# A language-model tower with routed experts: expert chunks of finished segments placed among the turns of later rounds

### What does this kernel compute?

```python
def reference(x, ...):
    h = _L0_tok_ref(x, ...)                       # 4 layers: linear attention and a 128-512-128 MLP, layer norms
    h = h + _L0_attn_ref(_layernorm(h), ...)      # gated linear attention over each sequence
    h = h + _L0_ffn_ref(_layernorm(h), ...)       # the switch layer
    return h

def _L0_ffn_ref(x, switch_w, switch_b, expert_w, expert_b):      # x: 16384 rows of 128
    probs = softmax(xf @ switch_w.T + switch_b)
    route_probs, routes = probs.max(-1), probs.argmax(-1)
    oh = one_hot(routes, 16)
    pos = take_along_axis(cumsum(oh, axis=0), routes[:, None], axis=1)[:, 0] - 1
    capacity = int(1.2 * N / 16)                                  # 1228; keep = pos < capacity
    y = einsum("ecd,efd->ecf", buf, expert_w) + expert_b          # buf: the kept rows of each expert
    return where(keep, gathered, xf) * route_probs
```

### What was edited?

The rounds are cut into three segments: rounds 0 to 5 (18 tiles), 6 to 8 (9 tiles), 9 and 10 (5 tiles). Within each expert, every segment's rows now begin at a multiple of 128 slots, and there are 1,536 slots per expert. At a segment's end VectorE computes a table with the first row and the expert number of each chunk; SyncE stores it to DRAM, loads it back as one row and reads it into registers. With them it loads, for a group of four chunks, four times the rows, the expert's weights and the bias broadcast to all partitions: 12 transfers for a group.

There are 22, 13 and 9 groups in the three segments. An `x` in `TURNS` marks a place for a group: the 22 groups of segment 0 go among the turns of rounds 7 to 9, the 13 of segment 1 among those of rounds 10 and 11 (round 11 is what streams 1 and 2 have left), and the 9 of segment 2 come after all turns. A group is four transposes into one bank, one copy of 128x512, four products, and on VectorE four normalizations, four operations that put bias and residual in the output buffer, and four that add the product. The second product for the bias is gone. The order strings of all engines, the bank numbers and the points at which streams 1 and 2 are cut over the rounds are new.

```diff
-CHUNKS = 10
+CHUNKS = 12
 SLOTS = CHUNKS * P
+SEGMENTS = [(6, 7, 10), (9, 10, 12), (11, None, None)]
+PART = 4
+XSLOTS = 8
 FAR = 1.0e6
...
     "pool": (
-        "cacccceeeaaaaed"),
+        "axxcxcccxxxexxbaeaeaaed"),
 }
...
+def parts(k, tiles):
+    return -(-(tiles * SEQS + E - 1) // PART)
...
+def chunk_steps(engine, n, ahead):
+    if engine in ("act", "pool"):
+        return [(1, g) for g in range(n)]
+    if not ahead:
+        return [(part, g) for g in range(n) for part in (1, 2)]
+    order = [(1, 0)]
+    for g in range(n):
+        if g + 1 < n:
+            order.append((1, g + 1))
+        order.append((2, g))
+    return order
+def due_chunks(engine, it, at, groups):
+    halves = 1 if engine in ("act", "pool") else 2
+    place, half = at // halves, at % halves
+    for k, (_, first, end) in enumerate(SEGMENTS):
+        if first is None or not first <= it < end:
+            continue
+        n, total = (it - first) * XSLOTS + place, (end - first) * XSLOTS
+        begin, stop = -(-n * groups[k] // total), -(-(n + 1) * groups[k] // total)
+        if begin == stop:
+            continue
+        todo = chunk_steps(engine, groups[k], False)
+        if halves == 1:
+            chosen = todo[begin:stop]
+        elif half == 0:
+            chosen = todo[2 * begin:2 * begin + 1]
+        else:
+            chosen = todo[2 * begin + 1:2 * stop]
+        for part, g in chosen:
+            yield part, k, g
...
+            if turn == "x":
+                for part, k, g in due_chunks(engine, it, at, groups):
+                    chunk(part, k, g, at)
+                at += 1
+            elif turn in runs:
                 next(runs[turn])
         for run in runs.values():
             assert next(run, "end") == "end"
+    for k, (_, first, end) in enumerate(SEGMENTS):
+        if first is None:
+            for part, g in chunk_steps(engine, groups[k], True):
+                chunk(part, k, g, None)
...
+            def chunk_table(k):
                 for s in range(STREAMS):
-                    tile_out(it, s)
-            for s in range(LAST):
-                tile_out(ROUNDS - 1, s)
+                    rounds = ends[k] if s < LAST else min(ends[k], ROUNDS - 1)
+                    sp.wait_ge(row_out[s], 16 * SEQS * rounds)
+                sp.wait_ge(seg_done, k + 1)
+                sp.dma_start(table_dram, table[:]).then_inc(table_out, 16)
+                sp.wait_ge(table_out, 16 * (k + 1))
+                sp.dma_start(table_row[:], table_dram.rearrange("p c -> (p c)").unsqueeze(0)).then_inc(table_in, 16)
+                sp.wait_ge(table_in, 16 * (k + 1))
+            def load_chunks(k, g):
+                if g == 0:
+                    chunk_table(k)
+                n = BEGIN[k] + g
+                if n >= 2:
+                    sp.wait_ge(f_o, n - 1)
+                for c in range(PART):
+                    j = 2 * (g * PART + c)
+                    row = sp.value_load(table_row[0:1, j:j + 1], min_val=0, max_val=E * SLOTS)
+                    e = sp.value_load(table_row[0:1, j + 1:j + 2], min_val=0, max_val=E - 1)
+                    sp.dma_start(xin[n % 2][:, c, :], slots_dram[bass.ds(row, P), :]).then_inc(f_in[n % 2], 16)
+                    sp.dma_start(win[n % 2][:, c, :], ew[:, bass.ds(e, 1), :].rearrange("p a d -> p (a d)")) \
+                        .then_inc(f_in[n % 2], 16)
+                    sp.dma_start(bin_[n % 2][:, c, :], eb[bass.ds(e, 1), :].to_broadcast([P, D])) \
+                        .then_inc(f_in[n % 2], 16)
+            loaded = [0] * len(SEGMENTS)
+            def load_ahead(it, place):
+                for k, (_, first, end) in enumerate(SEGMENTS):
+                    if first is not None and first <= it < end:
+                        n, total = (it - first) * XSLOTS + place + 2, (end - first) * XSLOTS
+                        until = min(-(-n * GROUPS[k] // total), GROUPS[k])
+                        for g in range(loaded[k], until):
+                            load_chunks(k, g)
+                        loaded[k] = max(loaded[k], until)
...
+            for k, (_, first, end) in enumerate(SEGMENTS):
+                if first is None:
+                    for g in range(GROUPS[k]):
+                        load_chunks(k, g)
...
+            def chunk(part, k, g, at):
+                n = BEGIN[k] + g
+                b = CHUNK_BANK[n][part - 1]
+                if part == 1:
+                    b = psum.hold_for_chunks(pe, b, f_xT, n + 1)
+                    pe.wait_ge(f_xf, n + 1)
+                    for c in range(PART):
+                        mm = pe.transpose(b[:, c * P:(c + 1) * P], xfn[:, c, :], ident[:])
+                    mm.then_inc(f_tr, 1)
+                else:
+                    b = psum.hold_for_chunks(pe, b, f_o, n + 1)
+                    pe.wait_ge(f_xT, n + 1)
+                    for c in range(PART):
+                        mm = pe.matmul(b[:, c * D:(c + 1) * D], xfT[:, c * P:(c + 1) * P], win[n % 2][:, c, :],
+                                       start=True, stop=True)
+                    mm.then_inc(f_y, 1)
+            take_turns("pe", stage, chunk, ROUNDS, LAST, GROUPS)
...
+            def chunk(part, k, g, at):
+                n = BEGIN[k] + g
+                act.wait_ge(f_tr, n + 1)
+                if n:
+                    act.wait_ge(f_y, n)
+                act.activation(xfT[:], banks[CHUNK_BANK[n][0]][:], ACT.Copy).then_inc(f_xT, 1)
+            take_turns("act", stage, chunk, ROUNDS, LAST, GROUPS)
...
+                for k, n in enumerate(tiles):
+                    if it * STREAMS + s + 1 == sum(tiles[:k + 1]):
+                        segment_end(k, before[:, 0 if s == STREAMS - 1 else (s + 1) * SEQS, :])
+                yield
+            def segment_end(k, total):
+                n = k * SEG
+                def after(i):
+                    dve.wait_ge(seg, n + i)
+                dve.tensor_scalar(capped[:], total, float(CAP), None, ALU.min).then_inc(seg, 1)
+                after(1)
...
+                after(7)
+                dve.tensor_tensor_scan(cum[:], onesf[:, 0:E], seg_r[:], 0.0, ALU.mult, ALU.add).then_inc(seg, 1)
+                after(8)
+                dve.tensor_tensor(cumex[:], cum[:], seg_r[:], ALU.subtract).then_inc(seg, 1)
+                dve.tensor_scalar(le[:], cum[:], chunk_row[:], None, ALU.is_le).then_inc(seg, 1)
+                after(9)
+                dve.tensor_scalar(lo_[:], cumex[:], chunk_row[:], None, ALU.is_le).then_inc(seg, 1)
+                dve.tensor_tensor(key[:], first_row[:], cumex[:], ALU.subtract).then_inc(seg, 1)
...
+                after(22)
+                dve.tensor_scalar(table[:, 0:1], found[:, 3:4], float(E * SLOTS), None, ALU.min).then_inc(seg_done, 1)
+                dve.tensor_tensor(first_row[:], first_row[:], seg_r[:], ALU.add).then_inc(seg, 1)
...
+            def chunk(part, k, g, at):
+                n = BEGIN[k] + g
+                b = n % 2
+                if part == 1:
+                    dve.wait_ge(f_in[b], 16 * 3 * PART * (n // 2 + 1))
+                    if n:
+                        dve.wait_ge(f_tr, n)
+                    for c in range(PART):
+                        mean, rstd = xin[b][:, c, D:D + 1], xin[b][:, c, D + 1:D + 2]
+                        last = dve.tensor_scalar(xfn[:, c, :], xin[b][:, c, 0:D], mean, rstd, ALU.subtract, ALU.mult)
+                    last.then_inc(f_xf, 1)
+                    if n >= 2:
+                        dve.wait_ge(f_out[b], 16 * PART * (n // 2))
+                    dve.tensor_copy(idp[b][:], xin[b][:, :, D + 3])
+                    for c in range(PART):
+                        last = dve.scalar_tensor_tensor(out=yo[b][:, c, :], in0=bin_[b][:, c, :],
+                                                        scalar=xin[b][:, c, D + 2:D + 3], in1=xin[b][:, c, 0:D],
+                                                        op0=ALU.mult, op1=ALU.add)
+                    last.then_inc(f_yo, 1)
+                else:
+                    dve.wait_ge(f_yo, n + 1)
+                    dve.wait_ge(f_y, n + 1)
+                    for c in range(PART):
+                        last = dve.scalar_tensor_tensor(
+                            out=yo[b][:, c, :], in0=banks[CHUNK_BANK[n][1]][:, c * D:(c + 1) * D],
+                            scalar=xin[b][:, c, D + 2:D + 3], in1=yo[b][:, c, :], op0=ALU.mult, op1=ALU.add)
+                    last.then_inc(f_o, 1)
+            take_turns("dve", stage, chunk, ROUNDS, LAST, GROUPS)
...
+            def chunk(part, k, g, at):
+                n = BEGIN[k] + g
+                if g == 0:
+                    for s in range(STREAMS):
+                        pool.wait_ge(plain_out[s], 16 * (ends[k] if s < LAST else min(ends[k], ROUNDS - 1)))
+                wait_alone(pool, f_o, n + 1)
+                for c in range(PART):
+                    pool.indirect_dma_start(out, bass.IndirectOffsetOnAxis(ap=idp[n % 2][:, c:c + 1], axis=0),
```

(147 more changed lines are left out.)

138 lines of the change are left out of this document (56 added, 82 removed).

### Where does the old version spend its time?

One profiled execution on the slowest core, in us unless ns is written; L12 is line 12 of the kernel. 1 busy time (PEld: TensorE's weight loads), 2 busy tenths in 40 slices (PEclk: granted clock), 3 DMA queues, 4 the chain that ended last, 5 costly groups with the idle time before them and its releaser, 6 DMA issues.

```text
span 2826.1 us, 30406 instructions
## 1 busy us (share of the span) xinstructions
PE 2671.2 (95%) x10096; PEld 1650.1 (58%) x10096; DVE 1756.1 (62%) x4139; ACT 1595.8 (56%) x2793; POOL 431.0 (15%) x453
## 2 busy tenths in 40 slices
PE   4799999999999999999999999999999999867998
PEld 3455656665656565555665566565565656535666
DVE  4366666666766666666676676676676666543443
ACT  2465666666666666666666666666666666531111
POOL 2002001100200200200200110020020010005655
PEclk9999999999999999999999999999999999975555
DMA  9301000100100100000100000010010010002111
GB/s 178 59 0 19 8 7 12 17 7 1 22 5 5 17 6 5 17 6 5 18 6 5 13 10 5 1 21 1 5 17 5 5 13 5 5 5 78 59 47 31
DMA packets 60698, 53.27 MB, mean 19 GB/s; under 512 B 12556, under 2 KB 53325, under 8 KB 60417
## 3 DMA queue, kind: packets, MB, share of 16 engines
q1 hardware_dynamic: 47106, 34.81, 5.1%
q0 software_dynamic: 13440, 16.54, 3.7%
HBM read 24.25 MB, written 38.34 MB: 22 GB/s over the span
## 4 chain that ended last, share of the span: by engine, by line
PE 92%; DVE 3%; ACT 2%; issue 1%; SPq 1%; POOL 1%; DMA 0%; POOLq 0%; DVEq 0%
PE bank L503 29%; PE bank L588 16%; PE bank L556 9%; PE bank L624 4%; PE bank L605 4%; PE bank L550 4%; PE bank L538 4%; PE bank L542 4%; PE bank L718 4%; PE bank L633 4%; PE bank L716 2%; PE bank L710 2%; PE bank L655 1%; PE bank L656 1%; PE bank L597 1%
## 5 line engine op out<-in xcount | busy, mean ns | idle before, releaser
L588 PE MATMUL bank<-hid,w2s 128*128 128x512 f32 x1024 | 501.6, 599 | 0.0
L1418 POOL DMA_INDIRECT slot_rows<-row,slot x128 | 132.4, 1034 | 2171.8 <-DVE slot L1287 2140.9
L771 ACT ACTIVATE hid<-bank,zb 128x512 f32<-128x512 f32 x512 | 332.4, 682 | 103.7 <-PE bank L503 101.0
L556 PE MATMUL bank<-sq,mean_all 128*128 128x512 f32 x576 | 303.4, 608 | 34.0 <-ACT sq L785 33.5
L790 ACT ACTIVATE rs<-bank,eps_tower 128x512 f32<-128x512 f32 x256 | 176.0, 687 | 175.2 <-PE bank L556 173.6
L503 PE MATMUL bank<-x_hi,up_hi 128*128 128x512 f32 x512 | 255.4, 499 | 14.0 <-DVE x_hi L1097 12.8
L588 PEld LDWEIGHTS bank<-hid,w2s 128*128 128x128 f32 x1024 | 187.2, 189 | 115.6 <-issue 85.9
L503 PE MATMUL bank<-x_hi,up_lo 128*128 128x512 f32 x512 | 217.7, 425 | 0.0
L1092 DVE SCALAR_TENSOR_TENSOR x<-bank,zdown,rs 128x512 f32<-128x512 f32 x128 | 95.3, 746 | 193.0 <-ACT rs L793 193.0
L503 PE MATMUL bank<-x_lo,up_hi 128*128 128x512 f32 x512 | 214.8, 420 | 0.0
L785 ACT ACTIVATE sq<-bank,zdown 128x512 f32<-128x512 f32 x128 | 88.0, 688 | 202.7 <-PE bank L588 200.9
(11 more groups left out here) (260 smaller groups left out, 5654.7 us busy)
## 6 DMA issues: line engine op xcount, KB each, us to landing
slot_rows<-void_row SPq DMA_DIRECT2D x16, 660.0 KB, 13.5
out_rows<-plain SPq DMA_DIRECT2D x32, 256.0 KB, 2.3
w1s<-slot_rows SPq DMA_DIRECT2D x8, 660.0 KB, 3.9
xin<-slot_rows SPq DMA_DIRECT2D x8, 660.0 KB, 4.0
out_rows<-hid,idp POOLq DMA_INDIRECT x160, 2.1
rows<-in_emb,idx POOLq DMA_INDIRECT x132, 3.7
slot_rows<-row,slot POOLq DMA_INDIRECT x128, 2.3
w1s<-in_w SPq DMA_DIRECT2D x1, 1024.0 KB, 7.9
```

Of the source, the lines that this page charges most:

```text
L556: pe.matmul(b[:], mean_all[:], sq[s][:], start=True, stop=True).then_inc(s_var[s], 1)
L588: mm = pe.matmul(z[:], w2s[:, l, j, :], hid[s][:, j, :], start=False, stop=j == FB - 1)
L771: act.activation(hid[s][:, j, :], bank(s, f"up{j}", l)[:], ACT.Relu, bias=zb1[:, l, j:j + 1]) \
L1418: pool.indirect_dma_start(slots_dram, bass.IndirectOffsetOnAxis(ap=slot[s][:, q:q + 1], axis=0), row[s][:, q, :], None, bounds_check=E * S ...
```

### How long did it take before?

| | |
|---|---|
| time, median of 3 runs | 2825.09 us (2824.38 to 3114.93) |
| profiled execution: its own time, its span | 2827.99 us, 2826.1 us |
| TensorE (PE) busy | 2671.2 us, 95% |
| VectorE (DVE) busy | 1756.1 us, 62% |
| ScalarE (ACT) busy | 1595.8 us, 56% |
| GpSimd (POOL) busy | 431.0 us, 15% |
| mean granted TensorE clock | 0.939 |
| last scatter to `slot_rows` issued, first load of the expert pass | 2552.12 us, 2554.44 us |
| first and last indirect store of the expert pass | 2562.8 us, 2820.8 us |

### Did it help?

Faster: a run takes 0.82% less time than it did.

The changed kernel takes 2802.63 us (median of 4 runs, 2799.84 to 2803.78) against 2825.99 us before. The ratio is 0.9918, with a 95% interval of 0.9898 to 0.9937. So the change saves 0.8%, which is clear of the noise but well within 2%; 4.4% was forecast. One of the four runs of the kernel before took 3114.93 us in a slower state of the chip and is left out of the ratio. The profiled execution has a span of 2801.0 us and a mean granted clock of 0.949.

A forecast was written before the change was run, and what follows sets the result against it. TensorE was taken to bound the kernel until 2552 us, then the expert pass alone. Last scatter about 2609, landing, table and first load to 2621, tail 68, stores 8: about 2697, with waits 2700 us, range 2655 to 2765.

The forecast's parts named there:

- TensorE bounds the rounds, the expert pass runs alone at the end: Kernel before: TensorE busy 99 of 100 us in full rounds until 2552; expert pass alone from 2554 to 2826, 272 us.
- 22 groups among full rounds cost 2 us each, 44 us: Rounds 7 to 9: TensorE has no slack, so 22 groups of 4 x 0.50 = 2 us add 44 us.
- 13 groups in the last rounds cost 13 us: Rounds 10 and 11: TensorE has gaps, so 13 groups count half and add 13 us.
- The last scatter lands at 2611 and the table goes out at once: End of rounds: last scatter moves from 2552 to about 2609, lands 2.3 us later, then the table goes out.
- Table 5 us, first group 5 us: Before the tail: the table goes out and back in 5 us, the first group loads in 5 us, reaching 2621.
- With two buffers, a chain of 15 us gives 7.5 us a group, 68 us for nine: Tail of 9 groups: a chain of some 15 us with two buffers sets 7.5 us a group, 68 us.
- The last stores add 8 us: End of the kernel: the last stores add 8 us, ending at about 2697.
- The strongest way to the other side: Slow SyncE: 3 us of TensorE for each of 35 groups, tail 14 us a group, 2863 us; no chance of its own.

### Why was the prediction wrong?

The prediction was 2700 us, in a range of 2655 to 2765, by a sum that ends at 2697; the kernel took 2802.63. **The main cause is the tail:** the nine groups behind the last turn do not overlap. In their order the second part of group g (products and sum) stands behind the first part of g+1 and so waits for the load of g+1; with two load buffers, SyncE may load g+2 only when the second part of g is over. So issue, landing and work follow each other, and a group takes 18.3 us. Undoing this order alone, one word of the program, brought the kernel to 2742.4 us, 60 us less; keeping the order and adding a third load buffer brought it to 2744.8.

Step by step:

- *TensorE bounds the rounds, the expert pass runs alone at the end.* Right: without chunks a round is the same 224 to 225 us in both kernels.
- *22 groups among full rounds cost 2 us each, 44 us.* The three rounds grew by 37 us over the changed kernel's own 224.2, and this is nearer to 44 than the reasoning deserved, as two errors pull against each other. The second and third round, with seven groups each and no wait, grew by 15.1 us together, 1.1 us a group. A group holds TensorE for 1.2 to 1.5 us and not for 2: four transposes take 0.44 us where 0.96 was counted, because the duration of one in the profile was taken for its share of a row of them. And TensorE had gaps of 3 us in a round of 225 before and has 0.5 and 1.4 in these two of 232; the groups filled a part of them. The first round, with eight groups, grew by 22 us, 10.6 of them in one wait for the first group, which the sum did not have; behind it TensorE worked at a granted clock of 0.50 for some 6 us. The table for this group had been ready for 81 us, but it was sent only behind the segment's last scatter, which GpSimd's order string put behind scatters of the next tile.
- *13 groups in the last rounds cost 13 us.* Measured: 12.9, but 7.7 of them are again the wait for a first group. That the number fits is luck.
- Not foreseen: the new order strings start the first tile's end 6.4 us earlier and save 0.9 us a round, 11.8 us until tile 19. That part of the change was not tried alone, so its cause stays open. Altogether the last tile ends 35.5 us later than before, where 57 were counted.
- *The last scatter lands at 2611 and the table goes out at once.* The scatter was issued at 2588, 21 us earlier than counted, yet the table went out at 2615: SyncE was still issuing eight chunks of segment 1, 2.64 us each.
- *Table 5 us, first group 5 us.* From the start of the table store to the first normalization it is 20.3 us: 8.5 for the table's way out and back with the first two register reads, 9.3 for the issue of the twelve transfers and 2.5 for their landing, where 5 were thought of for all of the loading. 10 us lost.
- *With two buffers, a chain of 15 us gives 7.5 us a group, 68 us for nine.* **This is the step that failed.** The chain is 18.3 us, somewhat longer than 15, but the mistake is the division by two: it takes for granted that the load of one buffer runs beside the work on the other. The order string of the tail, which the diff shows (`order.append((1, g + 1))` ahead of `(2, g)`), forbids that. From the first normalization (2635.5) to the end of the last sum (2784.2) it took 149 us, 81 more than forecast. With the order undone the same stretch took 92 us, so the order accounts for 57 of the 81 and SyncE's rate for the other 24.
- *The last stores add 8 us.* 17. The last store is over 8 us after the last sum, and the program ends 8.8 us after that; in the kernel before it ended 4.3 us after its last store. What fills the 8.8 us is not shown. The order has a small part in it, as it hands GpSimd the last two groups nearly together, eight stores in a row: with the order undone the whole took 14.5 us.

4 + 10 + 81 + 9 is 104 us, the way from 2697 to the span of 2801.

The second cause is SyncE's rate. With the order undone the tail stands at 10.65 us a group, which is twelve transfers and eight register reads back to back. In plain order and with half of the register reads gone (the expert numbers left out), the kernel took 2717.9 us and a group 8.8; in plain order with the weights in one transfer and the bias left out, 2694.5 us and 7.6 us a group. That is the pace of the prediction, but it took the plain order and five transfers a group in place of twelve to reach it. The strongest way to the other side that was named (a slow SyncE holding TensorE 3 us at each of 35 places, and 14 us a group in the tail) did not come true: TensorE was held at the first group of a segment and not at each, and in the tail SyncE's own rate is 10.65 us a group; the 18.3 came from the order.

The Trainium skill, *Perfetto Trace Analysis*, "What 'DMA-bound' means", says that a kernel can be bound by the sequencer of the engine that issues its transfers, to be seen from transfers packed solid on that engine. The trace agrees for the kernel in plain order, whose SyncE has no wait between its groups from 2620 to 2715 us, though the transfers themselves fill only 1.0 of the 2.64 us of a chunk and the register reads with what goes with them most of the rest. It was not the first limit of the changed kernel, where SyncE stood still for 55.4 of 186 us. The Trainium skill, *DMA: Bandwidth & Descriptors*, "Latency and other measured facts", gives about 600 ns as the least time of a `tensor_load`; the measured 0.6 us (2.64 less 2.05) for one register read and what goes with it agrees. The Trainium skill, *DMA: Bandwidth & Descriptors*, "Rules for kernel authors", advises to coalesce many small transfers into one large one. By that, wide weights and bias should have helped. The runs agree for the weights (256 KB landed 3.0 us behind the issue, though no run widens the weights alone), and not for the bias, whose source is one row of 512 bytes: with its wide transfer the landing took 7.4 us.

### What carries over to other kernels?

Where two buffers are used in turn, write down for one period which step waits for which, across all engines, before dividing a chain by two: if step B of item g stands behind step A of item g+1, the pair of buffers is full while both are waited for, and either a third buffer or the plain order is needed. Work that is moved under a busy stage should be priced for the engine that feeds it as well: here the groups under the rounds cost TensorE little, while the last of them kept SyncE from starting the tail. Count transfers and register reads on the issuing queue as work with a duration of its own, as one counts matmuls. And where work of a segment is to start early, look at when the last piece that it needs is sent: here the last scatter of a segment stood in GpSimd's order behind scatters that were ready only 70 us later.

### What did the runs show of the hardware?

- On SyncE, a transfer with an address from a register took 0.4 to 0.5 us of the queue (the transfers of a chunk start 0.52 and 0.43 us apart) and a register read 0.6 us, so that a chunk of 194 KB in three transfers took 2.64 us to issue and its last transfer only 2.5 us more to land.
- A transfer of 256 KB that read one DRAM row of 512 bytes for all partitions and four times over ended in a foot at about 44 GB/s and landed 7.4 us behind its issue, while one of the same size and the same pieces that read 128 different rows landed in 3.0 us. In the foot a packet took 31 ns, as it did where the rate was highest, but only 2.5 of the 16 DMA engines were at work in place of 10. Why so few take part was not tried.
- Four transposes in a row held TensorE for 0.44 us at clock 1.00, 0.11 us each, though the profile gives each of them 0.27 us. A group of four transposes and four products held it for 1.2 to 1.5 us and lengthened a round in which TensorE was busy 98.6% by 1.1 us.
- After a wait of 10.6 us in an otherwise full round TensorE's granted clock was 0.50 in the 6 us that followed, and 1.00 again behind them.
